# Local attention ahead of a product-key expert layer: the values' matmuls directly behind the joined product, the next rows' transposes behind them

## The chip, the cores and the metric

The kernel runs on the 8 cores of one Trainium2 chip. Every core gets its own share of the rows and its own copies of the weights; no core waits for another. The time is that of the slowest core, in microseconds on the device (us), and a kernel's time is the median of several runs. The times of before are 613.68 us as the median of 3 runs, from 611.24 to 614.03 us.

## The reference

The input x has the shape 2 x 4096 x 256. First comes an attention over five neighbours, then a layer of experts that are picked by product keys:

```
x = x + attn(layernorm(x))          # window of 2 rows to either side
    Q, K, V = x@Wq+bq, x@Wk+bk, x@Wv+bv
    scores = (Q . K over the window) / sqrt(256), softmax, @ V
x = x + ffn(layernorm(x))
    xn = batch norm over all 8192 rows (mean, var over rows)
    q = xn @ w_q.T ; sim = q . keys ; top 8 of each half ; top 8 of the 64 sums
    hmid = sigmoid(sc) * gelu(x . down[indices]) ; out = hmid @ up[indices]
```

## The kernel before

**Stages.** The first stage is the attention (to about 235 us), the second the experts. In between stand the sums over all rows that the batch norm needs. Since each core computes these sums over all 8192 rows by itself, each core runs the attention over all rows: 34 steps (`STEPS`) of 128 rows by 2 batches. Five of them (`OWN`) are the core's own rows and are stored.

**A step.** Let ln be the normalised rows. The scores are taken with one joined product: with A = Wq Wk' / 16, computed at the start, g = A ln, and the scores are g . ln plus a column that the values' matmul brings along (`wvu_sb` has 256 columns of Wv and one of biases). Products whose factors must be exact are split into high and low halves (`lnT_hi`, `lnT_lo`, `a_hi`, `a_lo`, `wv_hi`, `wv_lo`), three matmuls for one.

**The order of the work.** Five engine programs are written out by hand. Each is an `attention(half, par)` that is called for i from the first step to the last, and waits on semaphores by `wait`. An engine runs its own program in order. Work for neighbouring steps is mixed in one call, so for the call i:

- TensorE (`pe`), L680 to L732: the joined product of step i into `ps_g` (12 matmuls, L691); T, the transposes of the rows of step i+1 into `ps_t` (4, L664); V, the values of step i into the two banks `ps_v` (12, L706); the transposes of the probabilities of step i-1 (L712); in steps 10 to 13 the folding of the query weights with the keys (8, L655); the scores of step i (L721); the output of step i-1 (L731). The joined product waits for `lnT_split`, T for `ln_ready`, V for `v_ready` of the step before, the output for `prT_ready`.
- ScalarE (`act`): g out of PSUM (L889), the two copies of the transposed rows of step i+1, high half and whole (L894, L895), the copy of the values `vu` (L900), the copy of the turned probabilities `prT` (L904), the normalised rows of step i+2 (L911), squares for the sums (L918), the exponentials of step i (L922), and in two of three steps the rounding of a piece of the expert table (L932).
- VectorE (`dve`): inverse roots by small operations with the statistics and the output of older steps between them (L1057 to L1147), `lnT_lo`, the low half of the rows of step i+1 (L1157), the masked scores (L1167), the means and variances (L1182), the row maximum (L1186).
- GpSimd adds the sums (L566, L568), the residual (L544) and splits table pieces (L572). SP issues all DMAs from the same program.

**The constant mask.** `mask_constant` (VectorE, L1204 to L1208) adds a product of the biases to the band mask, once, in step 0, and gives `band_ready`. V of step 0 waits for that.

In the profile many tiles of the attention have the name flat, as they are pieces of one buffer; the two tiles of the weights' halves are named wgt_hi and wgt_lo, and PSUM is bank.

Of the kernel before, what the change touches and what calls it, by code (L numbers as in the profile page):

```python
# [19 lines left out]
def window_attention_peer_kernel(  # L20
# [58 lines left out]
    with ctx:  # L79
# [542 lines left out]
        def _(pe):  # L622
# [56 lines left out]
            def attention(half, par):  # L679
                i = 2 * half + par  # L680
                if is_step(i):
                    wait(pe, lnT_split, i + 1)
                    wait(pe, g_ready, i)
                    if i == 0:
                        pe.wait_ge(a_split, 1)
                        pe.wait_ge(wvu_ready, 2)
                    for m in range(HC):
                        terms = [(w[:, c, m * P:(m + 1) * P], x_[par][:, c, :]) for c in range(HC)
                                 for w, x_ in ((a_hi, ln_hi), (a_hi, ln_lo), (a_lo, ln_hi))]
                        for t_, (w, x_) in enumerate(terms):  # L690
                            last = mm(ps_g[:, m, :], w, x_, start=(t_ == 0), stop=(t_ == len(terms) - 1))  # L691
                    last.then_inc(g_done, 1)
                if is_step(i + 1):
                    transposes(i + 1)
                elif i + 1 == STEPS:
                    group_input(0)
                if is_step(i):
                    wait(pe, v_ready, i)
                    if i == 0:
                        pe.wait_ge(a_split, 2)  # L700
                        pe.wait_ge(band_ready, 1)
                    for b in range(NB):
                        terms = [(x_[par][:, c, b, :], w[:, c, :]) for c in range(HC)
                                 for x_, w in ((lnT_hi, wv_hi), (lnT_hi, wv_lo), (lnT_lo, wv_hi))]
                        for t_, (x_, w) in enumerate(terms):
                            last = mm(ps_v[b], x_, w, start=(t_ == 0), stop=(t_ == len(terms) - 1))  # L706
                    last.then_inc(v_done, 1)
                if is_step(i - 1):
                    wait(pe, prT_ready, i - 1)
                    wait(pe, p_ready, i)  # L710
                    for b in range(NB):
                        last = nc.tensor.transpose(ps_pt[:, b, :], pr[:, b, :], ident[:, :])  # L712
                    last.then_inc(pt_done, 1)
                if FOLD_AT <= i < FOLD_AT + 4:
                    wait(pe, x2_ready, i - 1)
                    fold_keys(i - FOLD_AT)
                if is_step(i):
                    wait(pe, g_ready, i + 1)
                    for b in range(NB):
                        for c in range(HC):  # L720
                            last = mm(ps_s[:, b, :], gT[:, c, b * P:(b + 1) * P], lnT[par][:, c, b, :],  # L721
                                      start=(c == 0), stop=(c == HC - 1))
                    last.then_inc(s_done, 1)
                if is_step(i - 1):
                    wait(pe, prT_ready, i)
                    wait(pe, v_ready, i)
                    wait(pe, x2_ready, i - 1)
                    if FOLD_AT <= i < FOLD_AT + 4:
                        pe.wait_ge(fold_copied, i - FOLD_AT + 1)
                    for b in range(NB):  # L730
                        last = mm(ps_o[:, b, :], prT[:, b, :], vu[1 - par][:, b, 0:H], start=True, stop=True)  # L731
                    last.then_inc(o_done, 1)  # L732
# [133 lines left out]
        def _(act):  # L866
# [17 lines left out]
            def attention(half, par):  # L884
                i = 2 * half + par
                if is_step(i):
                    wait(act, g_done, i + 1)
                    for m in range(HC):
                        last = a(gT[:, m, :], ps_g[:, m, :], ACT.Identity, bias=c_sb[:, m:m + 1])  # L889
                    last.then_inc(g_ready, 1)  # L890
                if is_step(i + 1):
                    wait(act, s_done, i)
                    wait(act, t_done, i + 2)
                    a(lnT_hi[1 - par], ps_t, ACT.Copy)  # L894
                    a(lnT[1 - par], ps_t, ACT.Copy).then_inc(lnT_ready, 1)  # L895
                if is_step(i):
                    wait(act, v_done, i + 1)
                    wait(act, o_done, i - 1)
                    for b in range(NB):
                        last = a(vu[par][:, b, :], ps_v[b][:, 0:H + 1], ACT.Copy)  # L900
                    last.then_inc(v_ready, 1)
                if is_step(i - 1):
                    wait(act, pt_done, i)
                    a(prT, ps_pt, ACT.Copy).then_inc(prT_ready, 1)  # L904
                if FOLD_AT <= i < FOLD_AT + 4:
                    copy_fold(i - FOLD_AT)
                if is_step(i + 2):
                    wait(act, norm_set, i + 3)
                    wait(act, t_done, i + 2)
                    for b in range(NB):  # L910
                        last = a(ln[:, b, :], x_sb[(i + 2) % RING][:, b, :], ACT.Identity,  # L911
                                 bias=nbias[par][:, b:b + 1], scale=rstd[par][:, b:b + 1])
                    last.then_inc(ln_ready, 1)
                n = i - 3
                if 0 <= n < STEPS - 2:
                    wait(act, ln2_ready, n + 1)
                    wait(act, stats_added, 2 * (n - 1))
                    a(sq[n % 2], ln2[1 - par], ACT.Square).then_inc(sq_ready, 1)  # L918
                if is_step(i):
                    wait(act, nmax_ready, i + 1)  # L920
                    for b in range(NB):
                        last = a(pr[:, b, :], sm[:, b, :], ACT.Exp, bias=nmax[:, b:b + 1],  # L922
                                 accum_out=rsum[par][:, b:b + 1])
                    last.then_inc(p_ready, 1)
                n = down_at(i)
                if 0 <= n < ST:
                    round_table(down_hi, n, down_staged)
# [93 lines left out]
        def _(dve):  # L1021
# [66 lines left out]
            def attention(half, par):  # L1088
# [42 lines left out]
                if is_step(i + 2) or is_step(i - 3):  # L1131
                    wait(dve, veps_ready, i + 3)
                    wait(dve, ln_ready, min(i, STEPS - 2) + 1 if i >= 0 else 0)
                    row_roots(rstd[par][:, :], rstd_p, ROOT * (i + 2), fill)
                    v.scalar_tensor_tensor(nbias[par][:, :], rstd_p[:, 0:NB], -1.0, mv[:, 0:NB, 0],
                                           ALU.mult, ALU.mult).then_inc(norm_set, 1)
                    n = i - 3
                    if is_step(n):
                        if n == 0:
                            dve.wait_ge(weights_in, 16 * 8)  # L1140
                        v.tensor_scalar(rstd[par][:, NB:2 * NB], rstd_p[:, NB:2 * NB], counted_sb[:, n:n + 1], None,
                                        ALU.mult).then_inc(counted_ready, 1)
                        dve.wait_ge(counted_ready, n + 1)
                        wait(dve, ln2_out[1 - par], 16 * stored(n - 2))
                        wait(dve, stats_added, 2 * min(n - 1, STEPS - 2))
                        for b in range(NB):
                            last = v.tensor_scalar(ln2[1 - par][:, b, :], x2[1 - par][:, b, :], mv[:, NB + b, 0:1],  # L1147
                                                   rstd[par][:, NB + b:NB + b + 1], ALU.subtract, ALU.mult)
                        last.then_inc(ln2_ready, 1)
                else:  # L1150
                    for f in fill:
                        f()
                if is_step(i + 1):
                    if i == -1:
                        split_products()
                    wait(dve, lnT_ready, i + 2)
                    v.tensor_tensor(lnT_lo[1 - par], ps_t, lnT_hi[1 - par], ALU.subtract).then_inc(lnT_split, 1)  # L1157
                    if i == -1:
                        split_values()
                if is_step(i):  # L1160
                    if i == 0:
                        mask_constant()
                    mask = blocked_sb[:, 0, :] if i == 0 else blocked_sb[:, 1, :] if i == OWN - 1 else band[:, :]
                    wait(dve, s_done, i + 1)
                    wait(dve, v_ready, i + 1)
# [286 lines left out]
```

## Time and profile before

| | |
|---|---|
| median of 3 runs | 613.68 us |
| the profiled execution, its own time | 612.59 us |
| its span, slowest core (core 7) | 610.8 us |
| spans of the 8 cores | 607.7 to 610.8 us |
| TensorE, VectorE, ScalarE, GpSimd busy | 566.4, 501.8, 287.6, 258.3 us |
| the first matmul of step 0, of step 33 | 19.92 us, 226.84 us |

The profiled execution's own time holds 1.8 us that lie outside its span. The busy times are sums over stages with different limits. A matmul's end is modelled, and matmuls overlap, so the time that a group of matmuls takes is read from the start of its first matmul to the start of the next group's first.

### The profile page before, as it was taken

What the parts mean: (1) busy time and instruction counts of PE and PEld (TensorE: products, weight loads), DVE (VectorE), ACT (ScalarE), POOL (GpSimd) and SP (SyncE); (2) the same over time, 40 slices, a digit from 0 to 9 for tenths busy, and PEclk for the clock granted to TensorE, in tenths of its full rate; (3) what the DMA queues carried; (4) which work ended last, traced back from release to release, by engine and by line L of the source; (5) the groups of instructions that cost most, each with busy time, mean ns of one, the idle gap of its engine ahead of it and who ended that gap; (6) DMA issues with size and microseconds to landing.
All of it is one profiled execution on the core that took longest, in us unless ns stands there. A gap on an engine that the chain in (4) does not pass through costs nothing.

```text
span 610.8 us, 12638 instructions; the slowest of 8 cores (607.7 to 610.8 us)
## 1 busy us (share of the span) xinstructions
PE 566.4 (93%) x4216; PEld 530.4 (87%) x4216; DVE 501.8 (82%) x1959; ACT 287.6 (47%) x718; POOL 258.3 (42%) x212
## 2 busy tenths in 40 slices
PE   4799599999999996987899999999999999999997
PEld 3699499988989996865898989999899899999987
DVE  3589688899999999399999999978888788886543
ACT  2389578889999883355111223223232132221132
POOL 4107376677887764066001043433413323444300
PEclk9899989999999998997899999999999999999999
DMA  7025864355453400575432414333344243323264
GB/s 185 6 78 166 240 212 120 94 150 155 121 155 105 122 3 1 109 192 167 138 86 71 121 54 124 118 105 104 88 122 119 71 121 91 84 70 104 71 170 107
DMA packets 46672, 69.00 MB, mean 113 GB/s; under 512 B 5264, under 2 KB 21648, under 8 KB 46608
## 3 DMA queue, kind: packets, MB, share of 16 engines
q1 hardware_dynamic: 46608, 68.20, 40.7%
q8 instruction: 34, 0.56, 0.4%
q14 instruction: 30, 0.25, 0.2%
HBM read 56.64 MB, written 11.53 MB: 112 GB/s over the span
## 4 chain that ended last, share of the span: by engine, by line
PE 44%; DVE 15%; issue 1%; ACT 0%; POOL 0%; DVEq 0%
PE bank L830 15%; PE bank L799 15%; PE bank L817 9%; PE bank L769 3%; DVE cols_gate L1330 2%; DVE topi L1254 2%; DVE rows_hot L1320 2%; DVE cols_hot L1320 1%; DVE top L1248 1%; DVE grid L1350 1%; PE bank L743 1%; DVE besti L1276 1%; DVE hot L1292 1%; DVE part L1300 1%; DVE best L1271 1%
## 5 line engine op out<-in xcount | busy, mean ns | idle before, releaser
L830 PE MATMUL bank<-cols_gate,rows_hot 128*128 128x64 f16 x1024 | 136.7, 303 | 5.3 <-DVE cols_gate L1330 5.3
L830 PEld LDWEIGHTS bank<-cols_gate,rows_hot 128*128 128x128 f16 x1024 | 120.0, 146 | 9.5 <-issue 3.6
L608 POOL TENSOR_TENSOR wgt_lo<-grid,wgt_hi 128x512 fp32r<-128x512 f32 x48 | 67.4, 1406 | 129.8 <-ACT wgt_hi L983 129.8
L983 ACT ACTIVATE wgt_hi<-grid 128x512 fp32r<-128x512 f32 x64 | 40.6, 635 | 134.1 <-PE bank L799 114.7
L963 ACT ACTIVATE grid<-bank 128x512 f32<-128x512 f32 x64 | 38.4, 602 | 95.3 <-PE bank L817 94.5
L817 PE MATMUL bank<-ln_hi,down_hi 128*128 128x256 f32 x256 | 78.5, 307 | 2.2 <-DMA down_lo<-down_lo_scratch 2.2
L1320 DVE TENSOR_TENSOR rows_hot<-iota_rows,codesT 128x1024 f16<-128x1024 f16 x64 | 52.1, 814 | 32.7 <-PE bank L830 31.0
L799 PE MATMUL bank<-up_hi,wgt_hi 128*128 128x256 f32 x256 | 77.4, 302 | 1.0 <-DVE xres L1311 0.9
L817 PE MATMUL bank<-ln_lo,down_hi 128*128 128x256 f32 x256 | 74.0, 289 | 0.0
L817 PE MATMUL bank<-ln_hi,down_lo 128*128 128x256 f32 x256 | 73.8, 288 | 0.0
L799 PE MATMUL bank<-up_lo,wgt_hi 128*128 128x256 f32 x256 | 72.0, 281 | 0.0
L799 PE MATMUL bank<-up_hi,wgt_lo 128*128 128x256 f32 x256 | 71.9, 281 | 0.0
L691 PE MATMUL bank<-ln_hi,wgt_lo 128*128 128x256 f32 x272 | 61.2, 309 | 8.5 <-DVE ln_lo L1157 8.2
L566 POOL TENSOR_TENSOR hot<-hot,flat 128x512 f32<-128x512 f32 x31 | 39.7, 1280 | 44.7 <-DVE flat L1147 44.7
L691 PEld LDWEIGHTS bank<-ln_hi,wgt_lo 128*128 128x128 f32 x272 | 46.4, 199 | 13.3 <-DVE ln_lo L1157 12.7
L706 PE MATMUL bank<-wgt_hi,ln_hi 128*128 128x258 f32 x272 | 54.6, 297 | 2.4 <-DVE flat L1206 2.4
L817 PEld LDWEIGHTS bank<-ln_hi,down_hi 128*128 128x128 f32 x256 | 51.0, 199 | 4.4 <-DMA down_lo<-down_lo_scratch 3.2
L544 POOL TENSOR_TENSOR flat<-flat 128x512 f32<-128x512 f32 x34 | 43.6, 1283 | 20.6 <-ACT flat L911 13.5
L817 PEld LDWEIGHTS bank<-ln_lo,down_hi 128*128 128x128 f32 x256 | 50.8, 198 | 1.2 <-issue 1.2
L799 PEld LDWEIGHTS bank<-up_hi,wgt_hi 128*128 128x128 f32 x256 | 49.2, 192 | 2.9 <-DVE wgt_lo L1339 2.6
L1330 DVE TENSOR_TENSOR cols_gate<-cols_hot,gate_parts 128x1024 f16<-128x1024 f16 x64 | 51.0, 797 | 0.1
L817 PEld LDWEIGHTS bank<-ln_hi,down_lo 128*128 128x128 f32 x256 | 50.7, 198 | 0.0
(147 smaller groups left out, 1410.5 us busy)
## 6 DMA issues: line engine op xcount, KB each, us to landing
down_lo<-down_lo_scratch SPq DMA_DIRECT2D x64, 256.0 KB, 3.5
up_lo<-up_lo_scratch SPq DMA_DIRECT2D x64, 256.0 KB, 2.8
flat<-x_tiles SPq DMA_DIRECT2D x34, 256.0 KB, 3.5
grid<-down_t SPq DMA_DIRECT2D x16, 256.0 KB, 4.7
down_lo_scratch<-down_lo SPq DMA_DIRECT2D x16, 256.0 KB, 4.2
grid<-up_c SPq DMA_DIRECT2D x16, 256.0 KB, 5.0
up_lo_scratch<-up_lo SPq DMA_DIRECT2D x16, 256.0 KB, 3.5
flat<-w_query SPq DMA_DIRECT2D x4, 512.0 KB, 9.7
```

The lines of the kernel that those rows point to most:

```text
L544: g.tensor_tensor(xb, xb, bv_sb[:, :].unsqueeze(1).broadcast_to([P, NB, H]), ALU.add).then_inc(xb_ready, 1)
L566: g.tensor_tensor(acc_mid[:, 0, :], acc_mid[:, 0, :], l2, ALU.add).then_inc(stats_added, 1)
L608: g.tensor_tensor(wgt_lo[s_ % 2][:, :, :].rearrange(tokens, b=ST), grid[d // ST % 2][:, :, s_, :, :].rearrange("p b c t -> p c b t"), wgt_ ...
L691: last = mm(ps_g[:, m, :], w, x_, start=(t_ == 0), stop=(t_ == len(terms) - 1))
L706: last = mm(ps_v[b], x_, w, start=(t_ == 0), stop=(t_ == len(terms) - 1))
L799: last = mm(ps_y[:, u, :], w, t_, start=(s_ == 0 and m == 0), stop=(s_ == ST - 1 and m == len(terms) - 1))
L817: last = mm(ps_hid[s_ % 2][:, c * GT:(c + 1) * GT], w, x_, start=(m == 0), stop=(m == len(terms) - 1))
L830: last = mm(by_token[:, 2 * j:2 * j + 2, :], rows_hot[s_ % 2][:, :, j], cols_gate[s_ % 2][:, m, :, j], start=(m == 0), stop=(m == PARTS - 1))
L963: a(grid[d // ST % 2][:, :, d % ST, :, :].rearrange("p b c t -> p c b t"), ps_hid[d % 2][:, :].rearrange("p (c b t) -> p c b t", c=CS, b=S ...
L983: a(wgt_hi[s_ % 2][:, :, :].rearrange(tokens, b=ST), grid[r % 2][:, :, s_, :, :].rearrange("p b c t -> p c b t"), ACT.Copy).then_inc(wgt_r ...
L1320: last = v.tensor_tensor(hits[s_ % 2][:, :, :], iota[:, :, :], codesT[u][:, a_, j:j + PS].unsqueeze(1).broadcast_to(iota.shape), ALU.is_equal)
L1330: v.tensor_tensor(cols_gate[s_ % 2][:, :, :, :], cols_hot[s_ % 2][:, :, :].unsqueeze(1).broadcast_to(shape), gate_parts[u][:, :, j:j + PS] ...
```

## The change

In TensorE's program T stands behind V instead of ahead of it. In ScalarE's program the copies of the transposed rows stand behind the copy of the values. In VectorE's program `mask_constant` stands ahead of the split of step 1's rows instead of behind it, as V of step 0, which needs it, now stands ahead of the transposes that this split needs.

```diff
@@ TensorE, attention(i)
                     last.then_inc(g_done, 1)
-                if is_step(i + 1):
-                    transposes(i + 1)
-                elif i + 1 == STEPS:
-                    group_input(0)
                 if is_step(i):
                     wait(pe, v_ready, i)
...
                     last.then_inc(v_done, 1)
+                if is_step(i + 1):
+                    transposes(i + 1)
+                elif i + 1 == STEPS:
+                    group_input(0)
@@ ScalarE, attention(i)
                     last.then_inc(g_ready, 1)
-                if is_step(i + 1):
-                    wait(act, s_done, i)
-                    wait(act, t_done, i + 2)
-                    a(lnT_hi[1 - par], ps_t, ACT.Copy)
-                    a(lnT[1 - par], ps_t, ACT.Copy).then_inc(lnT_ready, 1)
                 if is_step(i):
                     wait(act, v_done, i + 1)
                     wait(act, o_done, i - 1)
                     for b in range(NB):
                         last = a(vu[par][:, b, :], ps_v[b][:, 0:H + 1], ACT.Copy)
                     last.then_inc(v_ready, 1)
+                if is_step(i + 1):
+                    wait(act, s_done, i)
+                    wait(act, t_done, i + 2)
+                    a(lnT_hi[1 - par], ps_t, ACT.Copy)
+                    a(lnT[1 - par], ps_t, ACT.Copy).then_inc(lnT_ready, 1)
@@ VectorE, attention(i)
+                if i == 0:
+                    mask_constant()
                 if is_step(i + 1):
...
                 if is_step(i):
-                    if i == 0:
-                        mask_constant()
```

On TensorE, the turn from the joined product to the scores, before (T is L664, V is L706, the probabilities' transposes L712, the scores L721, the output L731):

```order
L691 MATMUL bank<-ln_hi,wgt_lo 128x256
L664 MATMUL bank<-ident,flat 128x128 x4
L706 MATMUL bank<-wgt_hi,ln_hi 128x258 x2
...
L706 MATMUL bank<-wgt_hi,ln_lo 128x258
L712 MATMUL bank<-ident,flat 128x128 x2
L721 MATMUL bank<-flat 128x128 x4
L731 MATMUL bank<-flat 128x256 x2
```

and with the change (V is L702):

```order
L691 MATMUL bank<-ln_hi,wgt_lo 128x256
L702 MATMUL bank<-wgt_hi,ln_hi 128x258 x2
...
L702 MATMUL bank<-wgt_hi,ln_lo 128x258
L664 MATMUL bank<-ident,flat 128x128 x4
L712 MATMUL bank<-ident,flat 128x128 x2
L721 MATMUL bank<-flat 128x128 x4
L731 MATMUL bank<-flat 128x256 x2
```

The four transposes have moved past the twelve matmuls of V; nothing else has.

On ScalarE, one step, before (copies of the rows L894 and L895, of the values L900, of the probabilities L904):

```order
L889 ACTIVATE flat<-bank,c_sb 128x256 x2
L894 ACTIVATE ln_hi<-bank 128x512
L895 ACTIVATE flat<-bank 128x512
L900 ACTIVATE flat<-bank 128x257 x2
L904 ACTIVATE flat<-bank 128x256
L911 ACTIVATE flat<-flat,nbias,rstd 128x256 x2
L922 ACTIVATE flat,rsum<-flat,nmax 128x128 x2
```

and with the change (the values L895, the rows L900 and L901):

```order
L889 ACTIVATE flat<-bank,c_sb 128x256 x2
L895 ACTIVATE flat<-bank 128x257 x2
L900 ACTIVATE ln_hi<-bank 128x512
L901 ACTIVATE flat<-bank 128x512
L904 ACTIVATE flat<-bank 128x256
L911 ACTIVATE flat<-flat,nbias,rstd 128x256 x2
L922 ACTIVATE flat,rsum<-flat,nmax 128x128 x2
```

The copies of the rows now stand between the values and the probabilities.

On VectorE, step 0 with the change (the mask L1204 to L1208, the split of step 1's rows L1159, which stood ahead of them as L1157):

```order
L1135 SCALAR_TENSOR_TENSOR nbias<-bank,mv 128x2
L1204 TENSOR_SCALAR bqk_sb<-bank 128x1
L1206 TENSOR_SCALAR flat<-flat,bqk_sb 128x128
L1208 TENSOR_TENSOR flat<-flat 128x256
L1159 TENSOR_TENSOR ln_lo<-bank,ln_hi 128x512
L1167 SCALAR_TENSOR_TENSOR flat<-bank,flat 128x128 x2
```

The three mask operations have moved ahead of the split.

## Rows read from the trace of the kernel before

**Rows 1.** Timeline of TensorE, first matmuls of steps 2, 6, 9, 10, 14, 31, 33.

```profile
35.36 0.47 PE L691 MATMUL bank<-ln_hi,wgt_lo 128*128 128x256 f32 x1
...
57.55 0.47 PE L691 MATMUL bank<-ln_hi,wgt_lo 128*128 128x256 f32 x1
...
84.06 0.47 PE L691 MATMUL bank<-ln_hi,wgt_lo 128*128 128x256 f32 x1
...
89.71 0.39 PE L691 MATMUL bank<-ln_hi,wgt_lo 128*128 128x256 f32 x1
...
118.06 0.47 PE L691 MATMUL bank<-ln_hi,wgt_lo 128*128 128x256 f32 x1
...
216.04 0.39 PE L691 MATMUL bank<-ln_hi,wgt_lo 128*128 128x256 f32 x1
...
226.84 0.47 PE L691 MATMUL bank<-ln_hi,wgt_lo 128*128 128x256 f32 x1
```

**Rows 2.** Busy time of each engine in three stretches; columns in the first line.

```profile
core 7: us, PE busy (x) PEld busy (x) DVE busy (x) ACT busy (x) POOL busy (x), PEclk, DMA share, GB/s
...
57.55:84.06 26.51, 19.66 (x128) 18.23 (x127) 17.82 (x88) 16.70 (x45) 14.49 (x12) 0.87 0.79 234
84.06:118.06 34.00, 34.00 (x277) 33.17 (x275) 29.42 (x141) 28.94 (x79) 22.75 (x18) 1.00 0.47 127
118.06:216.04 97.98, 95.13 (x716) 88.22 (x714) 96.16 (x476) 89.08 (x249) 76.42 (x61) 1.00 0.46 128
```

**Rows 3.** Waits in 118 to 216 us: total us, times, longest us.

```profile
ACT flat L922 <- DVE nmax L1186: 8.6, 16, 0.9
PEld bank L731 <- ACT flat L904: 4.1, 8, 0.6
PEld bank L691 <- DVE ln_lo L1157: 2.8, 8, 0.5
```

**Rows 4.** Groups by line, VectorE, 118 to 216 us: busy us, mean ns, idle us.

```profile
L1157 DVE TENSOR_TENSOR ln_lo<-bank,ln_hi 128x512 fp32r<-128x512 f32 x17 | 11.6, 683 | 0.0
```

**Rows 5.** Timeline of step 18: start us, us, engine, line, operation.

```profile
141.05 0.47 PE L691 MATMUL bank<-ln_hi,wgt_lo 128*128 128x256 f32 x1
...
142.62 0.60 PE L664 MATMUL bank<-ident,flat 128*128 128x128 f32 x4
...
142.97 0.48 PE L706 MATMUL bank<-wgt_hi,ln_hi 128*128 128x258 f32 x2
...
144.71 0.67 ACT L900 ACTIVATE flat<-bank 128x257 f32<-128x257 f32 x2
...
145.25 0.39 ACT L904 ACTIVATE flat<-bank 128x256 f32<-128x256 f32 x1
```

**Rows 6.** Timeline of step 19 and the start of step 20.

```profile
149.87 0.59 ACT L894 ACTIVATE ln_hi<-bank 128x512 fp32r<-128x512 f32 x1
...
150.35 0.60 ACT L895 ACTIVATE flat<-bank 128x512 f32<-128x512 f32 x1
...
150.83 0.67 ACT L900 ACTIVATE flat<-bank 128x257 f32<-128x257 f32 x2
...
151.36 0.41 ACT L904 ACTIVATE flat<-bank 128x256 f32<-128x256 f32 x1
...
151.82 1.13 PE L731 MATMUL bank<-flat 128*128 128x256 f32 x4 [0.38 <-ACT flat L904]
...
152.60 0.47 PE L691 MATMUL bank<-ln_hi,wgt_lo 128*128 128x256 f32 x1
```

**Rows 7.** Timeline of step 0 and the start of step 1.

```profile
22.73 0.16 DVE L1135 SCALAR_TENSOR_TENSOR nbias<-bank,mv 128x2 f32<-128x2 f32 x1
...
25.65 0.29 DVE L1206 TENSOR_SCALAR flat<-flat,bqk_sb 128x128 f32<-128x128 f32 x1
...
26.09 0.48 PE L706 MATMUL bank<-wgt_hi,ln_hi 128*128 128x258 f32 x2 [2.38 <-DVE flat L1206]
...
29.33 0.56 PE L691 MATMUL bank<-ln_hi,wgt_lo 128*128 128x256 f32 x1
```

## The prediction

> **What bounds the kernel now.** I read the stretches first, then who waited for whom, then the order of time of two steps. The attention runs in 34 equal steps, and each step begins on TensorE with the first matmul of the joined product; the starts of those matmuls cut the stage into four pieces [rows 1]. From step 2 to step 6 a step takes (57.55 − 35.36)/4 = 5.55 us; from 6 to 9 the three steps take 26.51 us; steps 10 to 13 take (118.06 − 89.71)/4 = 7.09 us, because eight small matmuls of the weight folding are added to each; from step 14 to step 31 it is (216.04 − 118.06)/17 = 5.76 us; the last two periods are 10.80/2 = 5.40 us.
>
> Each piece has its own limit [rows 2]. In the long piece VectorE is busy 96.16 of 97.98 us, 98%, while TensorE has pauses. In steps 6 to 9 everything has pauses but the DMA engines, at a share of 0.79 and 234 GB/s: rows arrive late. In 84.06 to 118.06 TensorE is busy all 34.00 us. The list of waits for the long piece says what VectorE's load does to the others [rows 3]: ScalarE's exponentials wait 16 times for the row maximum, 8.6 us in all, and TensorE's joined product waits 2.8 us in all for VectorE's low half of the rows. VectorE itself shows no idle time ahead of its 17 splits [rows 4]. So ScalarE and TensorE have room there, and the question is how much of it the new order uses up.
>
> **How a step is tied together.** In the step that begins at 141.05 [rows 5] TensorE issues the joined product (1.57 us until the next group starts at 142.62), then the transposes T of the next step's rows (0.35 us until 142.97), then the values' matmuls V. ScalarE can copy the values 1.74 us after V began (144.71), and 0.54 us later (145.25) it copies the turned probabilities. In the next step [rows 6] the two copies of the transposed rows take 0.48 us each (149.87, 150.35, 150.83), the copy of the turned probabilities starts 0.46 us ahead of the output matmuls that need it (151.36, 151.82), and these take 0.78 us until the following joined product starts (152.60). All queues run in order, so this closes a ring through TensorE and ScalarE. Before the change it is 1.57 + 0.35 + 1.74 + 0.54 + 0.46 + 0.78 = 5.44 us; the two copies of the rows are not in it, since T ends early enough for ScalarE to make them while V runs. The last two periods, in which VectorE has less to do, are 5.40 us each: the ring is measured there. Over the long piece it hides under VectorE's 5.76 us.
>
> **The change, term by term.**
>
> *The steady step.* No instruction is added or removed; the order on TensorE and ScalarE changes. T leaves the ring (minus 0.35 us), since V now follows the joined product directly. But ScalarE's queue now holds: copy of the values, which waits for the end of V; then the two copies of the transposed rows; then the turned probabilities. The two copies stand behind V and ahead of what the output matmuls wait for, so both enter the ring: plus 2 × 0.48 = 0.96 us. The ring becomes 1.57 + 1.74 + 0.54 + 0.48 + 0.48 + 0.46 + 0.78 = 6.05 us. T itself does not delay it: it follows V's last matmul and is done 0.60 us later [rows 5], while ScalarE needs 0.54 us for the values. ScalarE idles ahead of the copy of the values until V ends.
>
> VectorE, which has 96.16/17 = 5.66 us of work for 6.05 us of step, becomes the one that waits, for the low half's input: the second copy ends 1.57 + 1.74 + 0.54 + 0.48 + 0.60 = 4.93 us into the step. Everything else on ScalarE (exponentials, squares, table rounding) lies behind the wait for the maximum and keeps its 8.6 us of slack [rows 3].
>
> The price by piece, always new period less old [rows 1]:
> - steps 14 to 31: 17 × (6.05 − 5.76) = +4.9 us
> - the last two periods: 2 × 6.05 − 10.80 = +1.3 us
> - step 9: 6.05 − 5.65 = +0.4 us
> - steps 10 to 13: 0, because TensorE's own sum is the limit there, and a sum has no order; the cover is TensorE's 34.00 us of 34.00 [rows 2]. Without it the loss would be under 0.1 us a step.
> - steps 2 to 5: 4 × 6.05 − 22.19 = +2.0 us.
>
> *The start.* The constant mask moves ahead of the split of step 1's rows. Before, VectorE finishes its roots at 22.73, waits for the copies of T, and has the band ready at 25.94; TensorE stands idle 2.38 us for it and starts V at 26.09, and step 1 begins at 29.33 [rows 7]. Now the three mask operations follow the roots at once, so V can start near 23.5. From there 1.74 + 0.54 + 0.48 + 0.60 to the second copy's end and 0.68 for the split give 27.6, a gain of 1.7 us if TensorE's clock is at its full 2.4 GHz level; at 1.2 GHz V lasts up to twice as long and the gain is gone. Step 1 itself stays at about 6.0 us. The bounds are 0 and 1.7; I take 0.9, the middle, since no row shows V at the start at either level.
>
> *The DMA-bound steps 6 to 9.* They are entered 2.0 − 0.9 = 1.1 us late. The loads there are issued by the progress of the steps, so lateness may pass through whole; or the DMA engines are the limit in absolute time, and it is swallowed. Bounds 0 and 1.1 (1.8 with no gain at the start); I take half, 0.6.
>
> The sum: 0.6 + 0.4 + 4.9 + 1.3 = 7.2 us. The attention's end releases the column sums, and these the choice of experts, so it goes through to the end. Against the profiled execution's 612.6 us that gives 619.8; the median of the runs shown is 1.1 us above that execution, so the forecast for a median is **620.9 us**.
>
> A rule that speaks against this: the Trainium skill, Perfetto Trace Analysis, Identifying the Most-Contended Engine, says that the engine of highest occupancy is the bottleneck, and that gains come from there. The occupancy row agrees that this is VectorE at 98% [rows 2]; by the rule alone an order that leaves VectorE's work as it is would leave the time at about 613.7. The row is a measurement of the old order, and the ring of 6.05 us is longer than VectorE's work, which is why I weigh it lower.
>
> **The rivals.**
>
> *VectorE stays the limit, and nothing changes.* This needs a ring of at most 5.76 us, so 0.29 less than I add up: the two copies would have to overlap V after all, or the output matmuls would have to follow the copy of the probabilities faster. For it: the second copy's end, 4.93 us, is close to when VectorE gets to its split, so VectorE need not be late at first. Against it: the sum of the old ring came out within 0.04 us of the last two periods, with the same rows. Time: 613.7, less up to 1.7 for the start. This is also what the rule above gives. Chance 0.12.
>
> *Faster.* The mechanism is the place where TensorE idles 2.38 us ahead of the first values [rows 7], and the 1.8 us of pauses that VectorE has left in the long piece [rows 2]. Both could go if the values' earlier copy lets VectorE run through: 613.7 − 1.7 − 1.8 = 610.2. It decides where the ring falls under VectorE's 5.66 us of work. The pauses on TensorE ahead of the output matmuls, 4.1 us in 8 waits for ScalarE's copy [rows 3], speak against: ScalarE is already late for them at times, and the change puts more ahead of that copy. Chance 0.05.
>
> *Much slower, through TensorE's clock.* The output matmuls will wait some 0.5 us in every step. In the stretch from 57.55, where TensorE was idle 6.9 us in all, the granted clock is 0.87 on average, so part of it was at the lower level; in the long piece, with pauses up to 0.6 us [rows 3], it is 1.00 [rows 2]. If the pauses did bring the lower level, matmul time in a step of about 5.4 us would double at worst, up to 5 us in some 25 steps, past 700 us. The pauses of the old order are as long as those I expect, so chance 0.02.
> The Trainium skill, TensorE: Matmul & The Clock Gate, HAM oscillation, has idle gaps of TensorE bring its clock down; the row at 1.00 shows that gaps of this size did not.
>
> That the change does not do what it says can be left out: the new order of both queues is fixed in the program.
>
> **How the numbers follow.** My forecast has 0.81. Its own range: ring terms off by 0.05 us on either side of two waits move 20 periods by 2 us; start and DMA steps move the sum from −0.6 to +1.2; the runs of before spread over 611.2 to 614.0, 1.4 us on either side. That makes 616.5 to 625.5. Half a percent, about what a measurement of this kernel can tell from no change, is 3.1 us, so slower begins at 616.8 and faster at 610.6. To the range of the forecast I add a little of the case without change at the low end: 616 to 625.5, which leaves out 0.2. Slower: 0.81 and 0.02 for the clock, 0.83; same: 0.12; faster: 0.05.
>
> **What would show it.** Right: from step 14 on, first matmuls of the joined product about 6.05 us apart; ScalarE waiting for V ahead of the values; the output matmuls waiting for ScalarE's copy of the probabilities in nearly every step, some 0.5 us; VectorE idle 0.2 to 0.4 us ahead of its split, and its busy share down to about 93%. Steps 10 to 13 still 7.1 us. The pause ahead of the first values gone. Wrong: a spacing of 5.8 us or less, or ScalarE's copies of the rows starting before V ends; then the ring as I add it does not exist. A granted clock below 1.00 in the long piece would mean the third rival.

## The result and the profile after

The changed kernel takes 619.94 us (median of 10 runs), the kernel before 613.39 us in the same comparison (10 runs): a ratio of 1.0105, 95% interval 1.0091 to 1.0119, or some 6.4 us more. The forecast was 620.9 us in a range of 616.0 to 625.5. In a later set of runs the ratio was again 1.0105 (1.0078 to 1.0132). The profiled execution took 619.22 us; its slowest core is core 1 with a span of 617.4 us, the others have 612.2 to 615.4 us. On several chips part of the cores ran the expert stage at a granted clock near 0.81, for the kernel before as for the others, which makes a whole time some 8 to 10 us longer (before is 621 to 623 us there); so the experiments are read by the starts of the attention's steps, which lie ahead of that stage, and every mean span below is of those cores alone whose granted clock over the whole execution stayed above 0.96.

Timeline of TensorE of the changed kernel, core 1: the first matmuls of steps 2, 6, 9, 10, 14, 31 and 33, the same that [rows 1] shows of before.

```profile
34.33 0.47 PE L691 MATMUL bank<-ln_hi,wgt_lo 128*128 128x256 f32 x1
...
58.24 0.47 PE L691 MATMUL bank<-ln_hi,wgt_lo 128*128 128x256 f32 x1
...
85.19 0.47 PE L691 MATMUL bank<-ln_hi,wgt_lo 128*128 128x256 f32 x1
...
91.15 0.47 PE L691 MATMUL bank<-ln_hi,wgt_lo 128*128 128x256 f32 x1
...
119.61 0.47 PE L691 MATMUL bank<-ln_hi,wgt_lo 128*128 128x256 f32 x1
...
221.24 0.47 PE L691 MATMUL bank<-ln_hi,wgt_lo 128*128 128x256 f32 x1
...
233.19 0.47 PE L691 MATMUL bank<-ln_hi,wgt_lo 128*128 128x256 f32 x1
```

The differences of these starts say where the time went. From step 9 to step 33 the slowest core takes 148.00 us where it took 142.78 us [rows 1]: 5.22 us more, of which 3.65 lie in the 17 steps from 14 to 31 (101.63 against 97.98 us), 1.15 in the last two, 0.31 in step 9 and 0.11 in steps 10 to 13. The other 1.13 us are the start of step 9, 85.19 against 84.06. So 6.35 us of the profiled execution's 6.63 are there when step 33 starts. The comparison is of the slowest cores of two executions, core 7 before and core 1 after.

A single core carries its own hazards, so here are the same pieces as means over the eight cores:

| piece | before | after | change | predicted |
|---|---|---|---|---|
| step 0 to 1 | 9.79 | 8.86 | -0.93 | -0.9 |
| steps 2 to 5 | 22.21 | 23.87 | +1.66 | +2.0 |
| steps 6 to 8 | 25.98 | 24.84 | -1.14 | -0.5 |
| step 9 | 5.66 | 5.95 | +0.3 | +0.4 |
| steps 10 to 13 | 28.36 | 28.48 | +0.1 | 0 |
| steps 14 to 30 | 97.96 | 101.47 | +3.5 | +4.9 |
| steps 31 and 32 | 10.80 | 11.93 | +1.13 | +1.3 |
| start of step 33 | 225.76 | 230.41 | +4.65 | +7.2 |

The start of step 0 and step 1 itself make up the rest of the last row.

Busy time of each engine on core 1 of the changed kernel, in the stretches of [rows 2] and in the last two periods:

```profile
core 1: us, PE busy (x) PEld busy (x) DVE busy (x) ACT busy (x) POOL busy (x), PEclk, DMA share, GB/s
58.24:85.19 26.95, 19.72 (x128) 18.12 (x127) 17.35 (x85) 16.79 (x45) 14.21 (x12) 0.87 0.75 228
85.19:119.61 34.42, 33.96 (x276) 33.24 (x275) 29.70 (x142) 29.30 (x79) 22.80 (x18) 1.00 0.43 126
119.61:221.24 101.63, 93.84 (x716) 88.77 (x715) 99.00 (x477) 90.61 (x249) 77.15 (x61) 1.00 0.41 123
221.24:233.19 11.95, 11.03 (x86) 10.44 (x85) 10.58 (x51) 9.89 (x28) 8.01 (x8) 1.00 0.00 1
```

In the long piece VectorE still shows 97% (99.00 of 101.63 us) and TensorE's clock is 1.00. By this view alone nothing has changed hands. The waits of the same 101.63 us (total us, times, longest us) say otherwise:

```profile
POOL hot L566 <- DVE flat L1147: 16.8, 17, 1.6
PEld bank L731 <- ACT flat L904: 11.0, 17, 0.6
ACT flat L895 <- PE bank L702: 8.0, 17, 0.6
PE bank L731 <- ACT flat L904: 7.8, 17, 0.5
```

The output matmuls now wait for ScalarE's copy of the probabilities in all 17 steps, 11.0 us in all, where they waited in 8 for 4.1 us [rows 3], and ScalarE waits for the end of V in all 17. The two waits for VectorE, of the exponentials and of the joined product [rows 3], are no longer among the costly ones. Ahead of the split of the rows VectorE, which never waited there [rows 4], now has 0.8 us of idle time (the last column):

```profile
L1159 DVE TENSOR_TENSOR ln_lo<-bank,ln_hi 128x512 fp32r<-128x512 f32 x17 | 11.7, 688 | 0.8
```

Step 20 in the timeline of the changed kernel:

```profile
155.48 0.47 PE L691 MATMUL bank<-ln_hi,wgt_lo 128*128 128x256 f32 x1
...
157.08 0.40 PE L702 MATMUL bank<-wgt_hi,ln_hi 128*128 128x258 f32 x2
...
158.52 0.60 PE L664 MATMUL bank<-ident,flat 128*128 128x128 f32 x4
...
158.72 0.66 ACT L895 ACTIVATE flat<-bank 128x257 f32<-128x257 f32 x2 [0.36 <-PE bank L702]
158.72 1.27 POOL L544 TENSOR_TENSOR flat<-flat 128x512 f32<-128x512 f32 x1
...
159.27 0.61 ACT L900 ACTIVATE ln_hi<-bank 128x512 fp32r<-128x512 f32 x1
...
159.53 0.94 DVE L1147 TENSOR_SCALAR flat<-flat,mv,rstd 128x256 f32<-128x256 f32 x2
159.74 0.62 ACT L901 ACTIVATE flat<-bank 128x512 f32<-128x512 f32 x1
...
160.22 0.42 ACT L904 ACTIVATE flat<-bank 128x256 f32<-128x256 f32 x1
...
160.40 0.69 DVE L1159 TENSOR_TENSOR ln_lo<-bank,ln_hi 128x512 fp32r<-128x512 f32 x1
...
160.69 1.14 PE L731 MATMUL bank<-flat 128*128 128x256 f32 x4 [0.46 <-ACT flat L904]
...
161.47 0.47 PE L691 MATMUL bank<-ln_hi,wgt_lo 128*128 128x256 f32 x1
```

From start to start this is the ring: 1.60 for the joined product, 1.64 from V's start to the copy of the values, then 0.55, 0.47, 0.48 and 0.47 on ScalarE, and 0.78 from the output matmuls to the next joined product, 5.99 us. Each hand-over is the start that follows a wait, or follows the instruction ahead of it on its engine. The split at 160.40 lies beside the ring, not in it: in each of the 17 steps the next joined product starts 1.05 to 1.08 us behind the split's start; in e3 below, where it does wait for the split, it is 0.75 us.

The start on core 1, which [rows 7] shows of before:

```profile
22.28 0.29 DVE L1206 TENSOR_SCALAR flat<-flat,bqk_sb 128x128 f32<-128x128 f32 x1
...
22.71 0.77 PE L702 MATMUL bank<-wgt_hi,ln_hi 128*128 128x258 f32 x2 [0.56 <-DVE flat L1206]
...
25.43 1.06 PE L664 MATMUL bank<-ident,flat 128*128 128x128 f32 x4
...
27.71 0.69 DVE L1159 TENSOR_TENSOR ln_lo<-bank,ln_hi 128x512 fp32r<-128x512 f32 x1 [4.69 <-ACT flat L901]
...
28.46 0.39 PE L691 MATMUL bank<-ln_hi,wgt_lo 128*128 128x256 f32 x1 [0.32 <-DVE ln_lo L1159]
```

TensorE's pause ahead of V is 0.56 us instead of 2.38, but V runs 2.72 us (22.71 to 25.43), and a new pause has come: VectorE sits 4.69 us ahead of the split, since T now stands behind V, and ScalarE's copies behind both. On core 4 V takes 1.53 us. Windows over V alone, first core 4, then core 1, show why (the last but two is the granted clock):

```profile
core 4: us, PE busy (x) PEld busy (x) DVE busy (x) ACT busy (x) POOL busy (x), PEclk, DMA share, GB/s
...
21.90:24.50 2.60, 2.53 (x22) 2.56 (x23) 0.39 (x1) 1.18 (x5) 0.00 (x0) 0.99 0.00 0
```

```profile
22.70:25.50 2.80, 2.79 (x13) 2.80 (x14) 0.33 (x1) 0.33 (x1) 0.00 (x0) 0.50 0.00 0
```

At 0.50 of full speed, its 1.2 GHz level, core 1 needs 9.24 us from step 0 to step 1; at full speed core 4 needs 7.71. Of the eight cores six show 9.24 or 9.25 us and two 7.71 or 7.72. On both cores the joined product just ahead ran at 0.50.

### The profile page after: what moved, and what is told of

Same layout as the page of the kernel before. It is cut to its first block, busy times and chain, and to the rows that moved or that the text cites. A ratio compares the mean times of both kernels' runs of the same rounds, so it can differ in the third digit from the quotient of the medians.

```text
span 617.4 us, 12639 instructions; the slowest of 8 cores (612.2 to 617.4 us)
## 1 busy us (share of the span) xinstructions
PE 565.0 (92%) x4216; PEld 530.5 (86%) x4216; DVE 504.5 (82%) x1959; ACT 290.2 (47%) x718; POOL 259.4 (42%) x212
## 4 chain that ended last, share of the span: by engine, by line
PE 44%; DVE 14%; issue 2%; ACT 0%; POOL 0%; DVEq 0%
PE bank L830 15%; PE bank L799 15%; PE bank L817 9%; PE bank L769 3%; DVE cols_gate L1330 2%; DVE topi L1254 2%; DVE rows_hot L1320 2%; DVE cols_hot L1320 1%; DVE top L1248 1%; DVE grid L1350 1%; PE bank L743 1%; DVE besti L1276 1%; DVE part L1300 1%; DVE hot L1284 1%; DVE hot L1292 1%
## 5 line engine op out<-in xcount | busy, mean ns | idle before, releaser
L702 PE MATMUL bank<-wgt_hi,ln_hi 128*128 128x258 f32 x272 | 52.7, 291 | 0.6 <-DVE flat L1206 0.6
L544 POOL TENSOR_TENSOR flat<-flat 128x512 f32<-128x512 f32 x34 | 43.5, 1279 | 19.5 <-ACT flat L911 13.1
```

Of the source, the lines that this page charges most:

```text
L544: g.tensor_tensor(xb, xb, bv_sb[:, :].unsqueeze(1).broadcast_to([P, NB, H]), ALU.add).then_inc(xb_ready, 1)
```

## The experiments

The theory: the steady step is set by a ring through two queues that run in order, in which the two copies of the rows stand between the values and the turned probabilities. The first rival: VectorE, at 97% busy, still sets the step, and got slower. The second: it is merely the later T, or the later values, that costs. Unless another kernel is named, the edits are against the changed kernel. "Period" is the mean over eight cores of the time from step 14 to step 31, by 17; it is 5.762 us before and 5.969 us after.

**One queue changed, the other not.** In e1 TensorE and VectorE have the new order and ScalarE the old one:

```diff
@@ ScalarE, attention(i): against the changed kernel
+                if is_step(i + 1):
+                    wait(act, s_done, i)
+                    wait(act, t_done, i + 2)
+                    a(lnT_hi[1 - par], ps_t, ACT.Copy)
+                    a(lnT[1 - par], ps_t, ACT.Copy).then_inc(lnT_ready, 1)
                 if is_step(i):
                     wait(act, v_done, i + 1)
...
-                if is_step(i + 1):
-                    wait(act, s_done, i)
-                    wait(act, t_done, i + 2)
-                    a(lnT_hi[1 - par], ps_t, ACT.Copy)
-                    a(lnT[1 - par], ps_t, ACT.Copy).then_inc(lnT_ready, 1)
```

> The change on TensorE and VectorE alone; ScalarE keeps the order of before (rows, then values, then probabilities). Ring theory: the copies of the rows now wait for the transposes, which end 3.65 us into the step, and the values wait behind them: 3.68 + 0.48 + 0.48 + 0.54 + 0.47 + 0.77 = a period of 6.41 to 6.43 us, slower than the whole change's 5.98, time 8 to 9 us above it. Rival (the loss comes from VectorE's split being late): the second copy ends 0.1 us earlier than in the whole change, so the period falls to about 5.9 and the time to 618.

e2 is the counterpart: ScalarE and VectorE new, TensorE old.

```diff
@@ TensorE, attention(i): against the changed kernel
+                if is_step(i + 1):
+                    transposes(i + 1)
+                elif i + 1 == STEPS:
+                    group_input(0)
                 if is_step(i):
                     wait(pe, v_ready, i)
...
-                if is_step(i + 1):
-                    transposes(i + 1)
-                elif i + 1 == STEPS:
-                    group_input(0)
```

> The change on ScalarE and VectorE alone; TensorE keeps the order of before (transposes ahead of V). Ring theory: the transposes come back into the ring, 0.35 us, and the copies of the rows stay in it: 5.98 + 0.35 = a period of 6.33 us, time about 7 us above the whole change. So ScalarE's order is what costs, and TensorE's new order is a gain of 0.35 us within it. Rival (V directly behind the joined product costs, as the queue of TensorE holds the transposes back): with the old order on TensorE the period comes back to 5.76.

Measured: a period of 6.470 us for e1 (640.44 us, ratio 1.0285, 1.0261 to 1.0309) and 6.413 us for e2 (638.32 us, 1.0237, 1.0213 to 1.0261). The waits of e1, then of e2, from 119 to 215 us (14 steps):

```profile
PEld bank L731 <- ACT flat L904: 16.0, 14, 1.1
ACT ln_hi L894 <- PE bank L664: 14.8, 14, 1.1
```

```profile
PEld bank L731 <- ACT flat L904: 15.2, 14, 1.1
PE bank L731 <- ACT flat L904: 12.5, 14, 0.9
ACT flat L895 <- PE bank L706: 12.5, 14, 1.1
```

In e1 ScalarE waits for T with the values behind it, in e2 for V with the copies of the rows behind it; each time the output matmuls wait some 1.1 us for the copy at the queue's end. Either half alone is worse than both together: the two queues have to be in the same order. e1 came 0.04 us above its expected 6.43, e2 0.08 us above its 6.33.

**The disputed copies.** e3 takes one of the two copies out from between:

```diff
                     a(lnT_hi[1 - par], ps_t, ACT.Copy)
-                    a(lnT[1 - par], ps_t, ACT.Copy).then_inc(lnT_ready, 1)
                 if is_step(i - 1):
                     wait(act, pt_done, i)
                     a(prT, ps_pt, ACT.Copy).then_inc(prT_ready, 1)
+                if is_step(i + 1):
+                    a(lnT[1 - par], ps_t, ACT.Copy).then_inc(lnT_ready, 1)
```

> The changed kernel with the copy of the turned probabilities between the two copies of the transposed rows; VectorE's split still waits for both copies. Ring theory (the period is set by values, copies, probabilities, output matmuls, joined product; 5.98 us measured in the changed kernel): the probabilities leave 0.48 us earlier, so that ring falls to 5.49; the second copy ends 0.27 later, and the next ring, through VectorE's split, is 4.89 + 0.27 + 0.72 = 5.86 to 5.88 us. Period 5.87, time about 20 periods x 0.11 = 2.2 us under the changed kernel, 617.5. Rival (the step waits for VectorE's split, not for the output matmuls): the split comes 0.27 us later, period 6.25, time 625.

Measured: 5.835 us, 624.1 us on a chip where before has 621.04, ratio 1.0013 (0.9961 to 1.0065). Waits from 119 to 215 us:

```profile
PEld bank L691 <- DVE ln_lo L1160: 7.8, 16, 0.5
...
PEld bank L731 <- ACT flat L903: 2.5, 16, 0.2
```

The wait for the probabilities falls to 0.2 us at most, and the joined product waits for VectorE's split instead. So 0.13 of the 0.48 us came back, and then another limit was met, 0.07 us above the old period. The interval of the ratio is too wide to tell the 2.2 us that were expected of the whole time.

**A pad in the ring and a pad beside it.** A copy of 256 columns that nobody reads is added to ScalarE, in e6 ahead of the copy of the values, where ScalarE waits for V, in e7 ahead of the copy of the probabilities:

```diff
+        pad = shared(H)
@@ e6: ScalarE, ahead of the copy of the values
+                if is_step(i):
+                    a(pad, bv_sb, ACT.Copy)
                 if is_step(i):
                     wait(act, v_done, i + 1)
@@ e7: ScalarE, behind the copies of the rows
                     a(lnT[1 - par], ps_t, ACT.Copy).then_inc(lnT_ready, 1)
+                if is_step(i):
+                    a(pad, bv_sb, ACT.Copy)
                 if is_step(i - 1):
                     wait(act, pt_done, i)
```

> The changed kernel with one more copy of 128 by 256 elements a step on ScalarE (a constant into an unused tile), right ahead of the copy of the values, where ScalarE idles 0.47 us on average for V. Ring theory: it fits into that idle time; period 5.98 us as in the changed kernel, time unchanged. Rival (ScalarE's total work sets the period): some 0.3 us more a step, 6.28, 6 us in all.

> The same additional copy, but between the copies of the rows and the copy of the probabilities. Ring theory: it lies in the ring and adds its own spacing of about 0.3 us to each period: 6.28 us, about 6 us above the changed kernel. Rival (VectorE's split sets the period): the split does not see it, period 5.98, time unchanged.

Measured: 5.971 us for e6, as without the pad (ratio 1.0088, 1.0025 to 1.0152), and 6.283 us for e7, +0.31 (635.46 us, 1.023, 1.0209 to 1.0252). Waits from 119 to 215 us, e6 first:

```profile
PEld bank L732 <- ACT flat L907: 10.4, 16, 0.7
...
ACT flat L898 <- PE bank L703: 2.1, 7, 0.3
```

```profile
PEld bank L732 <- ACT flat L907: 14.4, 15, 1.2
...
ACT flat L896 <- PE bank L703: 8.5, 15, 0.6
```

The same work costs nothing where ScalarE was idle anyway (its wait for V goes from 8.0 us in 17 steps to 2.1 in 16 steps) and its full spacing where the ring passes. This excludes both rivals for the steady step: VectorE's work was not touched, nor T nor the values, and yet e7 costs 17 × 0.31 us. VectorE's split starts 4.9 us into the step with either pad (5.1 once in e7), as in the changed kernel, and in e7 the next joined product comes 1.32 to 1.38 us behind it, so TensorE does not wait for it. It also shows what ScalarE's 90.61 us of 101.63 are worth as a bound: more work on it costs nothing or everything, by its place.

**The values in halves.** V fills two banks; e8 lets ScalarE copy the first while the second is computed, e9 does that together with the edit of e3.

```diff
@@ TensorE
-                    last.then_inc(v_done, 1)
+                        last.then_inc(v_done, 1)
@@ ScalarE
-                    wait(act, v_done, i + 1)
                     wait(act, o_done, i - 1)
                     for b in range(NB):
+                        wait(act, v_done, NB * i + b + 1)
```

> The changed kernel, but V signals after each of its two banks, so that ScalarE copies the first half of the values while the second half is multiplied. Ring theory: V's end drops out of the ring for one copy; the copies of the rows can begin at the end of the transposes (3.04 + 0.60 + 0.04 = 3.68 us into the step instead of 3.77), so the period falls by about 0.09 to 5.89, time 618. If the transposes ended earlier than the rows say, 5.71, and VectorE's 5.76 is the limit, time 615.5. Rival (ScalarE's wait for V is no part of the ring): 5.98 and 619.9 as in the changed kernel.

> The last two edits together. Ring theory: first copy at 3.68, probabilities 4.16, second copy 4.43 to 5.03, split to 5.75, next joined product at 5.79: period 5.79, at the edge of VectorE's own 5.76; time 615 to 616. Rival (split theory): the second copy is later than in the changed kernel by 0.18, period 6.15, time 623.

Measured: 5.921 us for e8 (626.26 us, ratio 1.0088, 1.0056 to 1.012), 0.03 above its sum, and 5.791 us for e9 (623.53 us, 1.008, 1.0034 to 1.0126). In e9 step 33 starts at 225.78 us, mean of the cores, where before has 225.76: a period still 0.03 us longer than before's is made up for by the start. Its whole time is still longer than before's: the mean span is 610.6 us against 608.9 on that chip. Which piece keeps the 1.6 us, these runs do not show.

**The mask alone.** e5 is the kernel before with nothing but the third part of the change, the constant mask ahead of the split:

```diff
@@ VectorE, attention(i): against the kernel before
+                if i == 0:
+                    mask_constant()
                 if is_step(i + 1):
...
                 if is_step(i):
-                    if i == 0:
-                        mask_constant()
```

> The kernel before with only the constant mask moved ahead of the split of step 1's rows. Ring theory: long piece stays at 5.76 us a step, since neither queue of the ring is touched; V of step 0 no longer waits 2.4 us, so step 1 begins 0.5 to 2 us earlier, and the DMA-bound steps 6 to 9 swallow part of it: 613.4 less 0 to 1.5 us. Rival (the mask's place makes part of the loss): period above 5.76 us or a time above 614.

Measured: the period is 5.762 us, that of before; step 0 to step 1 takes 6.45 us instead of 9.79, and step 33 starts at 220.98, 4.8 us earlier. The whole time was 617.94 us where before had 621.04 (ratio 0.9976, 0.9934 to 1.0018). Its start, in a later profile (core 1 of e10):

```profile
23.34 1.06 PE L664 MATMUL bank<-ident,flat 128*128 128x128 f32 x4
...
23.68 0.29 DVE L1206 TENSOR_SCALAR flat<-flat,bqk_sb 128x128 f32<-128x128 f32 x1
...
24.12 0.77 PE L706 MATMUL bank<-wgt_hi,ln_hi 128*128 128x258 f32 x2
...
25.62 0.69 DVE L1159 TENSOR_TENSOR ln_lo<-bank,ln_hi 128x512 fp32r<-128x512 f32 x1 [1.19 <-ACT flat L895]
...
27.05 0.37 PE L691 MATMUL bank<-ln_hi,wgt_lo 128*128 128x256 f32 x1
```

With T ahead of V, ScalarE's copies and VectorE's split are made while V runs (the split at 25.62, 1.50 us behind V's start, not 5.00). They cost no time behind V, and step 1 starts when TensorE is through V and the scores. V begins as slowly as on core 1 of the changed kernel (0.77 us for its first two matmuls in both), but takes 2.13 us here and 2.72 there, as the granted clock rose from 0.50 to 1.00 while it ran. Two more sets of runs of this kernel, the first with the changed kernel on the same chip:

> The kernel before with the mask ahead of the split, timed again beside the changed kernel. From the first look: step 33 begins 4.8 us earlier on the mean of the cores (220.98 against 225.76 us), 3.4 of them in step 0 and the others in the DMA-bound steps; ring and VectorE's 5.76 us a step as before. Time 3 to 5 us under the kernel before, ratio 0.992 to 0.995. Rival (what is gained at the start is swallowed by the DMA-bound steps): ratio 0.999 to 1.001.

> The changed kernel on the same chip, for the comparison: ratio to the kernel before 1.009 to 1.012, period 5.97 us, whatever the clock of the expert stage is.

> The kernel before with the mask ahead of the split, once more, for an interval of its ratio: the runs so far that are undisturbed (609.1 and 610.0 us beside 611.9 to 613.8 of the kernel before) make it 0.994. Expected 0.992 to 0.997. Rival (no gain is left at the end): 0.999 to 1.001.

e10 and e12 start step 33 at 220.48 and 221.08 us, e11 at 230.45. The profiled execution of e10 took 610.02 us against 612.59 of before. e12 has a ratio of 1.0048 (0.998 to 1.0117) where 0.992 to 0.997 was expected, and for e10 there is none. So it is shown three times that the attention ends some 5 us earlier, mean of the cores. The intervals of the ratios of e5 and e12 hold 1, as these compare executions with different clocks in the expert stage. The mean spans, which leave cores with a lowered clock out, do differ: 605.6 us for e5 against 608.9 for before on the same chip, 605.9 against 609.6 for e10 and 605.6 against 609.3 for e12. So on three chips the mask alone makes a core 3.4 to 3.7 us faster, some 0.6%, less than at the attention's end. On the slowest core of the profiled executions the gain is smaller (step 33 at 223.69 us in e10, 226.84 before), and so is the span's, 608.2 against 610.8 us.

Moving the split ahead of the whole copy, so that only one copy stood in VectorE's way, was not tried.

## Why the prediction held, and where its terms were off

*The ring.* It is there, as the waits, step 20 and the two pads show. Its size was 6.05 us in the prediction and is 5.97. The term that was off is the 1.74 us from V's start to the copy of the values: it was read from a step in which T stands ahead of V [rows 5], and is 1.64 in step 20. With 0.08 us less in 17 steps the long piece costs 3.5 us, not 4.9, and the last two +1.13, not +1.3. The 8.6 us of slack that ScalarE's exponentials were to keep are used up: their wait for the maximum is no longer on the list, and no wait for the exponentials has come in its place.

*The sum.* 7.2 us were forecast; in the profiles step 33 starts 4.65 us later on the mean of the cores and 6.35 on the slowest, and the whole time is 6.4 us longer. In this pair of profiles the difference is spread: at step 9 the cores lay 2.6 us apart before (81.45 to 84.06) and 4.7 apart after (80.46 to 85.19). That is not the change's doing, as e3 with the same start has 2.6 us and e10, with the order of before, 4.9; nor is it made by the clock in step 0, as the six cores with 9.24 us there lie at 81.25 to 85.19. Over more executions most of the loss is on every core: the mean span is 615.4 us in the set of e11 and 609.6 for before on the same chip, 5.9 us more. So the 4.65 of one pair is low, and the forecast came close partly by luck: its terms are 2.5 us too high for that pair, 1.4 of them in the long piece and 0.6 in steps 6 to 8, and what filled the gap had no term in it. The low end of its range adds up to 616.9 and not 616.5 (620.9 − 2 − 0.6 − 1.4), and with no gain at the start steps 6 to 9 would be entered 2.0 us late and not 1.8; the forecast itself does not change by that.

*The DMA-bound steps.* Half of the 1.1 us that they receive was to be swallowed, and this step of the reasoning failed. They took 1.14 us less than before, entered 0.75 us late, which looks like lateness swallowed whole and more. The other runs say otherwise. With the mask alone step 6 starts 3.3 to 3.9 us earlier than before and step 9 does not catch up, but starts 4.8 to 5.3 us earlier; in e1 and e2 step 6 starts 3.1 and 2.7 us later, step 9 1.6 and 2.6. Over all cores of the 13 profiles the start of step 9 moves by 1.1 us for each us of step 6 (a straight line through 104 points), so in the main lateness passes through, the prediction's first alternative. The piece itself lasts 25.98 us in the one profile of before and 24.4 to 25.9 in the twelve others; why it varies stays open, and with it how much of the −1.14 belongs to the change.

*The start.* −0.93 us against −0.9, but as a mean of two cases, 9.24 and 7.71 us, not as something in the middle. Against the 9.41 us of before's core 7 these are gains of 0.17 and 1.70, close to the two bounds, 0 and 1.7, that the prediction gave for the two levels of the clock. What the prediction did not weigh is what the mask brings with the old order, −3.3 us or more (e5, e10, e12): the change takes most of the gain of its own third part away, because it puts T behind V in step 0 too.

*VectorE.* Here a step failed: a busy share of about 93% and 0.2 to 0.4 us of idle time ahead of each split were expected, and measured were 97% and 0.8 us in 17 steps. The second copy ends where the prediction put it: the split starts 4.92 us into step 20, against 4.93. But one of VectorE's operations stretches with the step: the normalisation (L1147) takes 466 ns for one where before has 416, which is 34 × 0.05 = 1.7 of the 2.84 us that VectorE's busy time grew. It is 417 ns in e3 and 547 in e7. The trace shows what it goes with: GpSimd's addition of the residual (L544). In ten of the 17 steps, step 20 among them, L544 still runs when the first of the two normalisations starts. That one then takes 597 to 636 ns and ends 0.15 us behind L544's end; in the other seven steps it takes 412 to 414. In e7 the ten take 636 to 933 ns, and again end 0.15 us behind the addition. The program has no semaphore between the two, and what ties them was not tested. So part of what this row counts as busy is waiting, and it does not set the step, as the split had room (1.05 to 1.08 us to the next joined product against 0.75 in e3).

*The rivals.* No change was excluded by the period, faster by the time, the clock by 1.00 in the windows. By the Trainium skill, Perfetto Trace Analysis, Identifying the Most-Contended Engine, the engine of highest occupancy is to be optimised first; after the change this still points to VectorE. The pads disagree: with 0.31 us per step from a ScalarE copy that VectorE never sees, the measurement decides.

## What to carry to other kernels

In a mixed pipeline of in-order queues, add up the ring from start to start, engine by engine; here an instruction cost its full spacing inside the ring and nothing beside it, as long as it fitted into the idle time there, and the busiest engine was not in it. The two queues that hand over to each other needed one order: either half of the reordering alone cost three times per step (0.71 and 0.65 us) what both together cost (0.21). Test the parts of a change apart, as the smallest part may hold the gain: the mask's new place alone brought the attention's end 5 us forward, and with the reordering around it that end came 4.65 us later than before.

## What was not expected of the hardware

The same program runs V of step 0 in 2.72 us on six cores and in 1.53 us on two, as the granted clock of that short stretch is 0.50 or 0.99; a pause of 0.56 or 0.57 us stands ahead of V on all eight. Which cores they are changes from run to run (4 and 5 in the one profile, 0 and 1 in e11).

A third clock showed in the expert stage. In e12 cores 2 and 3 were granted 0.81 from 319 to 478 us, the other six cores 1.00; here cores 0 and 2:

```profile
320.00:440.00 120.00, 118.93 (x922) 111.85 (x922) 109.80 (x343) 32.44 (x73) 38.19 (x28) 1.00 0.31 99
...
320.00:440.00 120.00, 120.00 (x872) 113.48 (x871) 101.85 (x340) 30.78 (x70) 36.80 (x26) 0.81 0.32 95
```

Core 2 gets through 872 matmuls where core 0 gets through 922, and the spans of cores 2 and 3 are 615.5 and 614.5 us, the others' 605.1 to 607.0. The Trainium skill, TensorE: Matmul & The Clock Gate, Part 1, tells of a limiter that takes a whole die to 13/16 (0.81) of its clock once three of its cores run dense matmuls. The 0.81 agrees with that number; but here two cores of a die were lowered and two were not, so on the whole die the trace disagrees. In all 182 executions on record whose cores are listed the lowered cores come in the pairs 0 and 1, 2 and 3, 4 and 5, 6 and 7, in 42 of them a single pair. What picks the pair stays open.
